# Three buffers for staged weights, two for their means, and another order of the work beside two plain pairs

**Profile.** The page is one execution under the profiler, slowest core; times in us unless marked ns, Lnnn a source line. Parts: engine busy times, 40 slices in busy tenths (PEclk is TensorE's granted clock), DMA queues, the critical chain, the costliest instruction groups (busy, mean ns, idle before and its releaser), DMA issues. The chain is left out here.

```text
span 261.0 us, 2908 instructions
## 1 busy us (share of the span) xinstructions
PE 242.9 (93%) x1096; PEld 200.3 (77%) x1096; DVE 177.3 (68%) x214; ACT 135.3 (52%) x188; POOL 1.2 (0%) x5
## 2 busy tenths in 40 slices
PE   8999999996499779997999899999999999999995
PEld 8988888884378568885878678888888888888883
DVE  4899689977756838785998989986784516343053
ACT  5399879597589537594653745372141333313000
POOL 1000000000000000000000000000000000000000
PEclk9999999999589979999999999999999999999999
DMA  6999207144935651533615512220027400000035
GB/s 191 409 409 402 79 10 241 75 164 158 352 133 185 252 207 54 190 102 139 241 21 224 178 65 80 80 82 1 0 83 214 187 0 0 3 0 0 0 111 213
DMA packets 12190, 36.11 MB, mean 138 GB/s; under 512 B 1296, under 2 KB 1808, under 8 KB 12176
## 3 DMA queue, kind: packets, MB, share of 16 engines
q1 hardware_dynamic: 12176, 35.92, 38.6%
HBM read 33.82 MB, written 2.10 MB: 138 GB/s over the span
## 5 line engine op out<-in xcount | busy, mean ns | idle before, releaser
L531 PE MATMUL psum<-w_high,y_high 128*128 128x512 f32 x112 | 43.6, 389 | 0.0
L532 PE MATMUL psum<-w_low,y_high 128*128 128x512 f32 x112 | 43.6, 389 | 0.0
L533 PE MATMUL psum<-w_high,y_low 128*128 128x512 f32 x112 | 43.6, 389 | 0.0
L437 PE MATMUL psum<-y_high,plain_w_high 128*128 128x512 f32 x66 | 27.3, 414 | 10.5 <-ACT hidden L689 6.2
L437 PE MATMUL psum<-y_high,w_high 128*128 128x512 f32 x88 | 35.0, 398 | 0.0
L441 PE MATMUL psum<-y_high,w_low 128*128 128x512 f32 x88 | 35.0, 397 | 0.0
L439 PE MATMUL psum<-y_low,w_high 128*128 128x512 f32 x88 | 34.9, 396 | 0.0
L1009 DVE TENSOR_TENSOR y_low<-hidden,y_high 128x1024 fp32r<-128x1024 f32 x14 | 17.0, 1223 | 25.5 <-ACT y_high L725 25.3
L725 ACT CAST y_high<-hidden 128x1024 fp32r<-128x1024 f32 x14 | 14.7, 1054 | 36.2 <-PE psum L533 35.0
L441 PE MATMUL psum<-y_high,plain_w_low 128*128 128x512 f32 x66 | 26.4, 401 | 0.0
L439 PE MATMUL psum<-y_low,plain_w_high 128*128 128x512 f32 x66 | 26.4, 401 | 0.0
(11 more groups left out here) (99 smaller groups left out, 406.0 us busy)
## 6 DMA issues: line engine op xcount, KB each, us to landing
ring<-in_m SPq DMA_DIRECT2D x34, 512.0 KB, 4.9
ring<-in_w SPq DMA_DIRECT2D x7, 512.0 KB, 3.7
scratch<-in_w SPq DMA_DIRECT2D x7, 512.0 KB, 4.2
hidden<-in_w SPq DMA_DIRECT2D x6, 512.0 KB, 13.2
hidden<-in_x SPq DMA_DIRECT2D x2, 1024.0 KB, 7.1
scratch<-in_x SPq DMA_DIRECT2D x1, 2048.0 KB, 10.1
out<-scratch SPq DMA_DIRECT2D x8, 256.0 KB, 2.2
hidden<-in_cond_w SPq DMA_DIRECT2D x1, 256.0 KB, 2.7
```

Source lines behind the costliest of these rows:

```text
L437: nc.tensor.matmul(dst, high[:, n], y_high[:, b + k, :], start=start and k == 0, stop=False, skip_group_check=True)
L531: nc.tensor.matmul(dst, h_high, w_high[:, w_set, m], start=start, stop=False)
L532: nc.tensor.matmul(dst, h_high, w_low[:, w_set, m], start=False, stop=False)
L533: return nc.tensor.matmul(dst, h_low, w_high[:, w_set, m], start=False, stop=stop)
```

**Starting point.**

| | before |
|---|---|
| median of 3 runs | 264.21 us (263.45 to 264.26) |
| profiled execution | 262.76 us, span 261.0 us |
| PE busy | 242.9 us (93%), 1096 matmuls |
| VectorE (DVE) busy | 177.3 us (68%) |
| ScalarE (ACT) busy | 135.3 us (52%) |
| mean DMA rate | 138 GB/s |
| granted TensorE clock, 60 to 70, 70 to 80, 80 to 90 us | 0.82, 0.84, 1.00 |

**Reference program.**

```python
def cond(x, condition, weights):              # x: 32 x 32 x 512
    return einsum('bct,bcd->bdt', x, weights[condition])

def binary_diff_weight(w, base):
    d = w - base
    return base + mean(abs(d)) * sign(d)      # one mean for the whole matrix

W1, W2, W3 = (binary_diff_weight(w, m) for w, m in ((w1, m1), (w2, m2), (w3, m3)))
gate = einsum('bsh,ih->bsi', y, W1)           # y = cond(x, ...), 1024 tokens x 512; W1: 1792 x 512
up   = einsum('bsh,ih->bsi', y, W3)
out  = x + einsum('bsi,hi->bsh', silu(gate) * up, W2)
```

**Change tried.** The staged weights get three buffers and the staged means two, each with semaphores of its own, where before two buffers of both were shared; the ring for reloaded means shrinks from four slots to three. `staged(r)` now waits for each of its two buffers apart, and all seven staged sets of W3 are issued ahead of the first reload. The first `absorb` and `signs` move ahead of the first coefficient. Around pairs 2 and 3 `classic(q, group)` replaces `second_pair`, with its last group before p6 of pair 3. In the loop over the steps, `signs` of the first staged set stands before `keep_p5`, and the mean of the next matrix is taken one step later, in a bank of the A and B products, with `c22` ahead of the coefficient. Fences below are cut where "..." stands.

```diff
@@ -31,8 +31,7 @@
     PAIR = 2 * UNIT
     QUAD = UNIT // 2
     PAIRS = TILES // 2
-    SETS_OF_STAGE = 2
-    RELOADS = 4
+    RELOADS = 3
     FIRST_RELOAD = PAIRS - RELOADS
     H_SLOTS = 4
     WARM_UP = 26
@@ -117,7 +116,8 @@
         comb = quarter[3]
-        stage = [(ring[:, 0:PAIR], ring[:, PAIR:2 * PAIR]), (quarter[1], ring[:, 2 * PAIR:3 * PAIR])]
+        stage_w = [quarter[1], ring[:, 2 * PAIR:3 * PAIR], ring[:, 3 * PAIR:4 * PAIR]]
+        stage_m = [ring[:, 0:PAIR], ring[:, PAIR:2 * PAIR]]
         psum = ctx.enter_context(nc.psum_tensor("psum", [P, 8, 512], F32))
         MEAN_BANK = 7
@@ -127,14 +127,17 @@
         AB_BANKS = [0, 2, 4]
         C_BANKS = [6, 7]
-        OUT_BANKS = [4, 5, 7, 0, 1, 6, 2, 3]
+        LAST = [AB_BANKS[(len(SEVEN) - 1 - i) % 3] for i in range(3)]
+        LAST_C = [C_BANKS[(len(SEVEN) - 1 - i) % 2] for i in range(2)]
+        OUT_BANKS = [LAST[2], LAST[2] + 1, LAST_C[1], LAST[1], LAST[1] + 1, LAST_C[0], LAST[0], LAST[0] + 1]
         itok_in = sem("itok_in")
         choices_in = sem("choices_in")
         diag_zeroed = sem("diag_zeroed")
         x_loaded = [sem(f"x_loaded{i}") for i in range(2)]
         w1_in = [sem(f"w1_in{c}") for c in range(CHUNKS)]
-        stream_in = [sem(f"stream_in{i}") for i in range(2)]
+        staged_w = [sem(f"staged_w{i}") for i in range(3)]
+        staged_m = [sem(f"staged_m{i}") for i in range(2)]
         reload_in = [sem(f"reload_in{i}") for i in range(RELOADS)]
         residual_in = sem("residual_in")
         out_done = sem("out_done")
@@ -232,7 +235,8 @@
             return kept_of[nth(q) % 2]
         def t_full(i):
-            return hidden[:, T_AT + i * PAIR:T_AT + (i + 1) * PAIR].rearrange("p (b t) -> p b t", b=2)
+            at = T_AT + i * PAIR if i < 3 else TILES * TOKENS - 2 * PAIR
+            return hidden[:, at:at + PAIR].rearrange("p (b t) -> p b t", b=2)
         def h_part(buf, u):
             first = (B11, T1, T2, B22)[u % H_SLOTS]
@@ -291,16 +295,23 @@
                 w, m = (w3_flat, m3_flat) if r < PAIRS else (w2_flat, m2_flat)
                 pair = slice(r % PAIRS * PAIR, (r % PAIRS + 1) * PAIR)
                 if r == 0:
+                    sp.wait_ge(t_added, 1)
+                elif r == 1:
+                    sp.wait_ge(plain_low_ready, 1)
+                elif r == 2:
+                    sp.wait_ge(plain_low_ready, 2)
+                    sp.wait_ge(sums_ready, 3)
+                else:
+                    sp.wait_ge(sign_done, r - 2)
+                    sp.wait_ge(abs_done, r - 2)
+                sp.dma_start(stage_w[r % 3], w[:, pair]).then_inc(staged_w[r % 3], 16)
+                if r == 0:
                     sp.wait_ge(early_low_ready, 2)
+                elif r == 1:
                     sp.wait_ge(first_low_ready, 3)
-                elif r == 1:
-                    sp.wait_ge(t_added, 1)
-                    sp.wait_ge(plain_low_ready, 1)
-                else:
-                    sp.wait_ge(sign_done, r - 1)
-                    sp.wait_ge(abs_done, r - 1)
-                sp.dma_start(stage[r % 2][0], w[:, pair]).then_inc(stream_in[r % 2], 16)
-                sp.dma_start(stage[r % 2][1], m[:, pair]).then_inc(stream_in[r % 2], 16)
+                else:
+                    sp.wait_ge(diff_ready, r - 1)
+                sp.dma_start(stage_m[r % 2], m[:, pair]).then_inc(staged_m[r % 2], 16)
             def reload(q):
@@ -313,13 +324,12 @@
                     sp.wait_ge(sums_ready, 3 * (nth(before) + 1))
                 sp.dma_start(slot(q), m[:, pair]).then_inc(reload_in[i % RELOADS], 16)
-            for r in range(5):
+            for r in range(PAIRS):
                 staged(r)
-            reload(PAIRS)
-            for i in range(5, 2 * PAIRS):
-                staged(i)
-                reload(i + 3)
-            for q in range(2 * PAIRS + 3, 3 * PAIRS):
+            for i in range(PAIRS):
+                reload(PAIRS + i)
+                staged(PAIRS + i)
+            for q in range(2 * PAIRS, 3 * PAIRS):
                 reload(q)
             sp.wait_ge(abs_done, 2 * PAIRS)
             sp.wait_ge(up_drained, PAIRS)
@@ -356,9 +366,12 @@
                     bank = psum[:, MEAN_BANK, 0:parts]
                 else:
                     pe.wait_ge(abs_done, phase * PAIRS)
-                    last = phase * PAIRS - 1
-                    pe.wait_ge(c12_ready, nth(last) - 1)
-                    bank = bank_c(last)[:, 0:parts]
+                    i = len(SEVEN) if phase == down else nth(phase * PAIRS)
+                    if i - 3 < GATE_SEVEN:
+                        pe.wait_ge(gate_drained, i - 2)
+                    else:
+                        pe.wait_ge(up_drained, i - 2 - GATE_SEVEN)
+                    bank = psum[:, AB_BANKS[i % 3], 0:parts]
                 nc.tensor.matmul(bank, mean_of[:], abs_sum[:, phase, 0:parts], start=True, stop=True)\
                   .then_inc(mean_summed, 1)
@@ -420,14 +433,14 @@
                                                     stop=(k == KT - 1))
                         last.then_inc(classic_summed, 1)
-            def second_pair(group):
+            def classic(q, group):
                 t, half = group // 2, group % 2
                 if group == 0:
-                    pe.wait_ge(plain_low_ready, 1)
+                    pe.wait_ge(plain_low_ready, q - 1)
                 if half == 0:
-                    pe.wait_ge(classic_drained, 1 + t)
-                whole(psum[:, STEP_BANKS[t] + half, :], 0, t * UNIT, half).then_inc(classic_summed, 1)
+                    pe.wait_ge(classic_drained, 2 * CLASSIC.index(q) - 1 + t)
+                whole(psum[:, STEP_BANKS[t] + half, :], q % 2, t * UNIT, half).then_inc(classic_summed, 1)
             def product(dst, high, low, part, b, start):
@@ -459,6 +472,8 @@
                     pe.wait_ge(gate_drained, i - 2)
                 else:
                     pe.wait_ge(up_drained, i - 2 - GATE_SEVEN)
+                if q == PAIRS:
+                    pe.wait_ge(coeff_ready, 2)
                 of_plain(bank_a(q), q, A11, B11, True).then_inc(p1_summed, 1)
             def p5(q):
@@ -471,8 +486,6 @@
                     pe.wait_ge(coeff_ready, 1)
                 else:
                     pe.wait_ge(c12_ready, i - 1)
-                    if q in (PAIRS - 1, 2 * PAIRS - 1):
-                        pe.wait_ge(coeff_ready, q // PAIRS + 2)
                 of_sums(bank_c(q), q, S1, T1, True).then_inc(p5_summed, 1)
             def p6(q):
@@ -503,23 +516,23 @@
             def first_step(q):
                 p1(q)
-                second_pair(1)
+                classic(q - 1, 1)
                 p5(q)
-                second_pair(2)
+                classic(q - 1, 2)
+                classic(q - 1, 3)
                 p6(q)
-                second_pair(3)
                 p3(q)
             def step(q):
                 p1(q)
                 p7(q - 1)
+                if q in (PAIRS - 1, 2 * PAIRS - 1):
+                    mean(q // PAIRS + 1, PAIRS)
                 p5(q)
                 p2(q - 1)
                 p6(q)
                 p4(q - 1)
-                if q in (PAIRS - 2, 2 * PAIRS - 2):
-                    mean(q // PAIRS + 1, PAIRS)
                 p3(q)
             def add_tile(u, g, start, stop):
@@ -534,14 +547,12 @@
             def bank_free(g):
-                if OUT_BANKS[g] in (4, 5):
-                    pe.wait_ge(up_drained, PAIRS - 2)
-                elif OUT_BANKS[g] in (0, 1):
-                    pe.wait_ge(up_drained, PAIRS - 1)
-                elif OUT_BANKS[g] in (2, 3):
-                    pe.wait_ge(up_drained, PAIRS)
-                else:
-                    pe.wait_ge(c12_ready, len(SEVEN) - 1 if OUT_BANKS[g] == C_BANKS[1] else len(SEVEN))
+                at = OUT_BANKS[g]
+                if at in C_BANKS:
+                    pe.wait_ge(c12_ready, len(SEVEN) - LAST_C.index(at))
+                else:
+                    pe.wait_ge(up_drained, PAIRS - LAST.index(at // 2 * 2))
+                    pe.wait_ge(coeff_ready, 3)
             def begin(u, groups):
@@ -579,7 +590,7 @@
             early_base(1)
             early_sign(1)
             first_pair()
-            second_pair(0)
+            classic(2, 0)
             first_step(SEVEN[0])
             for q in SEVEN[1:]:
                 step(q)
@@ -654,11 +665,11 @@
             def signs(r):
                 act.wait_ge(diff_ready, r + 1)
-                nc.scalar.activation(sign_of(PAIRS + r), stage[r % 2][0], ACT.Sign, saturate=False)\
+                nc.scalar.activation(sign_of(PAIRS + r), stage_w[r % 3], ACT.Sign, saturate=False)\
                   .then_inc(sign_done, 1)
             def abs_of_diff(r):
-                nc.scalar.activation(stage[r % 2][0], stage[r % 2][0], ACT.Abs,
+                nc.scalar.activation(stage_w[r % 3], stage_w[r % 3], ACT.Abs,
                                      accum_out=abs_sum[:, 1 + r // PAIRS, r % PAIRS:r % PAIRS + 1])\
```

(81 more changed lines are left out.)

**Forecast.** PE was taken to bound the kernel, busy 242.9 of 261.0 us, with most of the rest waits. The terms summed as 264.2 - 4.0 - 4.0 + 2 = 258.2 us; predicted 258.0 us, range 254.0 to 261.5.

**Effect.** Faster: a run takes 2.9% less time than it did.

The changed kernel took 256.22 us (median of 4 runs, 256.16 to 256.47) against 263.87 us before: a ratio of 0.971, with an interval of 0.969 to 0.973. That is 7.65 us, or 2.9%, off.

What follows compares the result with a forecast made beforehand.

Steps and rivals of the forecast that it cites:

- the low clock behind it: PE behind the 2.7 us wait for the second mean: granted clock down to 0.83, about 1.3 us lost outside the wait.
- The mean: PE ahead of the second matrix's mean: taking the sum a step later ends wait and low clock, 2.7 + 1.3 = 4.0 us off.
- The staged data: Second-block sums on VectorE: three buffers start transfers at least a step earlier, so four waits vanish, 3.5 us off.
- a like wait at 88 us: PE at 88 us: a wait like those for the second-block sums also goes, some 0.5 us more off.
- The front: PE's 6.2 us wait for plain pair 2's last activation: activation at about 70 us, wait grows by about 2 us.
- the subtraction itself: First subtraction, now ahead of the first coefficient: fits in 3.0 us in which VectorE idled.
- The rival: Front stalls further and three-slot ring makes reloads late in every up step: eats the 8 us, about 267 us; slower 0.07.

**Why the prediction was right, and where one of its reasons was not.**

The forecast was 258.0 us (254.0 to 261.5); measured were 256.22 us against 263.87 us. PE works the weights in pairs: 0 to 6 are the gate, 7 to 13 the up steps. A staged set is w and m of one later pair, loaded ahead for the mean of their difference.

**The main cause.** The change gained because it ended two groups of waits of PE: 2.7 us ahead of the mean of the second matrix together with the low clock behind it, and 3.5 us in four places of the up steps, where a sum on VectorE came late behind staged data. It paid with a front wait, ahead of pair 4, that grew from 6.24 to 8.69 us. Between pair 4 and pair 7 the traces give 4.6 us, behind pair 7 4.7 us, and 2.7 us are lost ahead of pair 4: 6.6 us of span.

**The mean.** Forecast: taking it a step later saves 4.0 us, 2.7 of wait and 1.3 of clock. Moved alone in the kernel before, it saved 4.3 us (259.41 against 263.74 us). The size was right by the medians, but a part of what was saved was lost again there: the first wait in the up steps grew from 1.74 to 2.53 us, with seven slow matmuls behind it. And in the changed kernel the last absolute value also comes early enough by itself: with the mean put back in its old place PE waited only 0.36 us there. In the kernel before, ScalarE's order alone, with the sign of the staged set and the copy of the fifth block product (p5) ahead of the rounding of the sums, cut the wait from 2.7 to 1.2 us. The last staged set of the mean also no longer arrives late: its subtraction waited 1.93 us for data before and not at all in the changed kernel. Several parts of the change remove the same wait, so their single gains do not add.

**The staged data.** Forecast: three buffers let the transfers start a step earlier, which ends all four waits in the up steps. The waits did end, 3.5 us of them, but the reason was wrong for most of them; this is the step that failed. With two buffers for the weights in the changed kernel only one wait of 0.73 us came back in the up steps (257.47 us). The staged sets are numbered 0 to 13; the four waits belong to sets 10 to 13. What held sets 11 to 13 was the order of SyncE's queue: a staged transfer stood behind a reload that waited for VectorE. The buffer of set 11 was free at 117.4 us and its transfer went out at 125.3 us. With each staged transfer from set 5 on put ahead of one more reload in the kernel before, and no buffer added, it went out at 117.7 us, the three later waits vanished, and the kernel took 261.13 against 263.52 us. The first wait, for set 10, was set mostly by ScalarE: the transfer of set 10 went out at 115.69 us, when ScalarE had summed set 8 in the same buffer, and the order of the signs alone cut the wait from 1.74 to 0.48 us, though the wait for set 12 then grew from 0.73 to 1.94 us. In the changed kernel the third buffer ended what the two orders leave of it, 0.73 us. So that the 3.5 us came out was in part luck: they ended because the change also held the two new orders. That the third buffer with the old queue order would have left the later waits is argued, not shown: the transfer of set 11 would still have stood behind the reload that went out at 124.87 us.

The Trainium skill ("TensorE: Matmul & The Clock Gate", in the section "Architectural detail: the array is 16× 32×32, not 1× 128×128") says that ScalarE and VectorE are strict FIFO. The trace of the changed kernel agrees: ScalarE stood idle for 3.32 us ahead of the second sign, with the rounding of pair 4's weights behind it (their input was complete at 52.7 us), and for 2.81 us ahead of the third sign, with the activation of pair 2's first products behind that.

**The size of each wait.** By parts, the forecast was 4.5 us won between pairs 4 and 7 (4.0 for the mean, 0.5 for a like wait at 88 us), 3.5 us behind pair 7 and 2 us lost in front, in all 6.0 us; the traces show 4.6, 4.7 and 2.7 us, in all 6.6 us. The up steps were thus put 1.2 us too low, mostly since a wait costs more than its row shows: the four matmul groups that waited in the kernel before start 10.27, 10.55 and 10.41 us apart, against 9.52 us for an undisturbed step, so the last three waits cost 0.75, 1.03 and 0.89 us where their rows show 0.45, 0.73 and 0.60 us. PE in the kernel before, at the mean and at these four places (start, duration, instruction, in brackets the idle time before):

```profile
92.96 0.39 PE L362 MATMUL psum<-abs_sum,mean_of 128*128 128x7 f32 x2 [2.73 <-ACT ring L661]
...
124.03 0.50 PE L437 MATMUL psum<-y_high,plain_w_high 128*128 128x512 f32 x1 [1.74 <-DVE scratch L983]
...
134.30 0.50 PE L437 MATMUL psum<-y_high,plain_w_high 128*128 128x512 f32 x1 [0.45 <-DVE scratch L983]
...
144.85 0.50 PE L437 MATMUL psum<-y_high,plain_w_high 128*128 128x512 f32 x1 [0.73 <-DVE scratch L983]
...
155.26 0.50 PE L437 MATMUL psum<-y_high,plain_w_high 128*128 128x512 f32 x1 [0.60 <-DVE scratch L983]
```

The other 1.1 us between 6.6 and the measured 7.65 us is what the profiled execution of before lay under its median. Within the middle part, PE's wait of 1.2 us (0.3 before) for the rounding rest of the token sum T4 had not been forecast; the kernel before with the order of the signs alone has it too.

**The front.** Forecast: the wait ahead of pair 4 grows by about 2 us, with the last activation at about 70 us. It grew by 2.45 us, with the activation at 70.53 us. The way to it was as forecast: the completion of pair 3 slipped to 44.3 us behind a sign, and the second and third subtractions ended at 54.97 and 61.09 us (54.7 and 60.8 forecast). One small thing was missed: the first sign, now ahead of the first casts, moved pair 1 by 0.24 us, though the subtraction itself did fit into idle time. That ScalarE's order sets this wait was shown by moving that one activation ahead of two absolute values and two signs in the changed kernel: the wait fell to 3.54 us and the kernel to 251.42 us. So the change left about 5 us there. Which of its edits ahead of pair 4 added the 2.45 us is argued from the traces; no run took them apart.

**The rival.** A slower kernel, by a longer front and late reloads from a ring of three slots, did not come. The front did stall further, but no wait for a reload shows in VectorE's waits. The three-slot ring, the separate buffers for the means and the new order of pair 2's products were not tried alone.

**What to carry to other kernels.**

When a transfer comes late, look at when its buffer was free and at what stood ahead of it in its issuing engine's queue before adding a buffer: here the order of the transfers in SyncE's queue ended three of the four waits that the third buffer was credited with. In an engine that runs in order, put what another engine waits for ahead of work that only prepares a later stage, and put such preparing work where the engine idles anyway. Where several edits remove the same wait, undo each from the changed kernel and try each alone in the old one; here the mean's place was worth 4.3 us alone and between 0.4 us (its wait) and 1.2 us (the medians) on top of the rest.

**What was not expected of the hardware.**

How much of the low clock falls behind a long wait changed from trace to trace, and it need not begin when the wait ends. PE in the changed kernel, about two microseconds after its 8.7 us wait, and then PE in the kernel with the last activation of pair 2 moved ahead, right after its wait (start, duration, instruction, in brackets the idle time before):

```profile
73.52 0.63 PE L452 MATMUL psum<-y_low,plain_w_high 128*128 128x512 f32 x1
73.94 0.63 PE L454 MATMUL psum<-y_high,plain_w_low 128*128 128x512 f32 x1
```

```profile
66.46 0.47 PE L450 MATMUL psum<-y_high,plain_w_high 128*128 128x512 f32 x1 [3.54 <-ACT hidden L702]
66.77 0.40 PE L452 MATMUL psum<-y_low,plain_w_high 128*128 128x512 f32 x1
67.00 0.40 PE L454 MATMUL psum<-y_high,plain_w_low 128*128 128x512 f32 x1
67.24 0.39 PE L450 MATMUL psum<-y_high,plain_w_high 128*128 128x512 f32 x1
67.46 0.57 PE L452 MATMUL psum<-y_low,plain_w_high 128*128 128x512 f32 x1
67.83 0.63 PE L454 MATMUL psum<-y_high,plain_w_low 128*128 128x512 f32 x1
```

At the lower level (1.2 GHz) the matmuls start 0.43 us apart, at the full clock (2.4 GHz) 0.227 us. Behind nearly the same wait of 8.69 to 8.70 us, three kernels showed 9, 14 and 7 matmuls at the wide spacing, and behind waits of 6.24 or 6.25 us four kernels showed 9, 11, 8 and 14; each costs 0.2 us. Part of the low clock lies within the wait, where it costs nothing: with PE idle from about 63 us in both, the granted clock of 66 to 69 us is 0.50 in the changed kernel and 0.74 with the mean put back in its old place; it is back at 1.00 in 76 to 78 us in the changed kernel, where the other still shows 0.58. In the second fence PE ran four matmuls at the full clock after a wait of 3.54 us and only then slowed. After a wait of 1.91 us nothing slowed in one kernel, and after 1.94 us eight matmuls did in another. The Trainium skill ("TensorE: Matmul & The Clock Gate", section "What's actually happening") says that the number of slow matmuls at a kernel's start varies from run to run of the same kernel. The counts here are taken behind waits, from one trace of each kernel, and vary likewise. The four runs of one kernel also differ: the changed kernel with two buffers for staged weights took 256.87 and 257.07 us at a granted clock of 0.987, and 257.87 and 258.01 us at 0.980. So a single profile of these kernels is uncertain by about 1 us from this alone. With the mean put back in its old place the span was 1.5 us longer, of which only 0.36 us was the mean's own wait.
